# Scan with gate: the end-of-block state copied by ScalarE ahead of its next write to the bank, in place of VectorE

**Trace summary.** The page is one execution under the profiler, slowest core; times in us unless marked ns, Lnnn a source line. Parts: engine busy times, 40 slices in busy tenths (PEclk is TensorE's granted clock), DMA queues, the critical chain, the costliest instruction groups (busy, mean ns, idle before and its releaser), DMA issues.

```text
span 2562.9 us, 39364 instructions
## 1 busy us (share of the span) xinstructions
PE 2384.6 (93%) x13764; PEld 1973.4 (77%) x13764; DVE 1955.8 (76%) x3118; ACT 1652.3 (64%) x2656; POOL 1186.6 (46%) x748
## 2 busy tenths in 40 slices
PE   6777889799999999799799999999999999999997
PEld 5777878799999999588576877768777687776876
DVE  5786755466666665367798998989989889898996
ACT  6544532455555555366678778787787777877774
POOL 1112253111011112531476776767667677676774
PEclk8889999899999999799899999999999999999999
DMA  8414334466656665352464555645656456555563
GB/s 281 99 35 104 75 103 128 160 209 212 210 199 214 206 213 175 111 166 90 149 207 149 196 192 190 200 158 192 199 186 200 156 195 204 174 196 162 190 205 112
DMA packets 240868, 435.89 MB, mean 170 GB/s; under 512 B 35137, under 2 KB 122881, under 8 KB 240658
## 3 DMA queue, kind: packets, MB, share of 16 engines
q1 hardware_dynamic: 234514, 416.37, 50.9%
q0 software_dynamic: 6144, 16.79, 2.1%
HBM read 355.44 MB, written 77.63 MB: 169 GB/s over the span
## 4 chain that ended last, share of the span: by engine, by line
PE 60%; DVE 19%; ACT 9%; issue 8%; DMA 2%; POOL 1%; SPq 1%; another core or an unknown queue 1%; POOLq 0%; DVEq 0%; ACTq 0%
PE pb L1535 14%; PE pb L1509 13%; DVE pb L1981 9%; PE pb L2285 4%; PE pb L2290 4%; PE pb L934 4%; PE pb L2184 4%; DVE UU L1987 3%; PE pb L2311 2%; PE pb L2253 2%; PE pb L2209 2%; PE pb L2267 2%; PE pb L2272 1%; PE pb L2200 1%; DVE Y L546 1%
## 5 line engine op out<-in xcount | busy, mean ns | idle before, releaser
L1913 POOL TENSOR_TENSOR UU<-dx,BB 128x1024 f32<-128x1024 f32 x256 | 608.3, 2390 | 267.9 <-PE pb L2184 267.8
L2112 ACT ACTIVATE pb<-dt,al 128x512 f32<-128x512 f32 x512 | 341.5, 686 | 200.7 <-DVE UU L1987 199.5
L1428 DVE TENSOR_TENSOR HL<-HF,HH 128x512 fp32r<-128x512 f32 x248 | 195.6, 789 | 270.3 <-ACT HH L1333 261.7
L1329 ACT ACTIVATE HF<-pb,BU 128x512 f32<-128x512 f32 x248 | 170.9, 689 | 312.4 <-PE pb L1509 281.5
L1987 DVE TENSOR_TENSOR UU<-pb,CC 128x512 f32<-128x512 f32 x512 | 351.3, 686 | 20.1 <-DMA CC<-bcd 1.9
L1981 DVE TENSOR_TENSOR_SCAN pb<-pb,hs,UU 128x512 f32<-128x512 f32 x256 | 328.3, 1283 | 33.6 <-POOL UU L1913 11.8
L1981 DVE TENSOR_TENSOR_SCAN pb<-pb,UU 128x512 f32<-128x512 f32 x256 | 312.8, 1222 | 42.6 <-ACT pb L2112 28.8
L1535 PE MATMUL pb<-W2h,HH 128*128 128x256 f32 x992 | 289.0, 291 | 6.2 <-issue 6.2
L1535 PE MATMUL pb<-W2h,HL 128*128 128x256 f32 x992 | 281.7, 284 | 4.5 <-issue 4.5
L1535 PE MATMUL pb<-W2l,HH 128*128 128x256 f32 x992 | 281.9, 284 | 4.1 <-issue 4.1
L1283 POOL TENSOR_TENSOR clo_b<-craw_b,chi_b 128x1024 fp32r<-128x1024 f32 x22 | 68.2, 3100 | 468.8 <-ACT chi_b L1341 468.8
(11 more groups left out here) (311 smaller groups left out, 4855.2 us busy)
## 6 DMA issues: line engine op xcount, KB each, us to landing
WH<-fhd SPq DMA_DIRECT2D x176, 512.0 KB, 3.4
BB<-bcd SPq DMA_DIRECT2D x256, 256.0 KB, 4.9
CC<-bcd SPq DMA_DIRECT2D x256, 256.0 KB, 4.8
raw<-in_w1a SPq DMA_DIRECT2D x23, 1024.0 KB, 5.0
raw<-in_w2a SPq DMA_DIRECT2D x23, 1024.0 KB, 7.8
xg<-zt SPq DMA_DIRECT2D x23, 512.0 KB, 8.3
TM<-xg SPq DMA_DIRECT2D x23, 512.0 KB, 8.6
yg<-YO SPq DMA_DIRECT2D x23, 512.0 KB, 3.1
```

The lines of the kernel that those rows point to most:

```text
L1329: e.activation(HF[q % 2][:], wbank("h", q)[:], ACT.Silu, bias=BU[i][:, it:it + 1]).then_inc(s_hf, 1)
L1428: e.tensor_tensor(HH[q % 4][1][:], HF[q % 2][:], HH[q % 4][0][:].bitcast(F32), ALU.subtract).then_inc(s_hl, 1)
L1913: e.tensor_tensor(ubuf(n)[:], dx[p][:], BB[n % 4][:].rearrange("p (a m) -> p a m", a=1).to_broadcast([P, 2, 512]), ALU.mult).then_inc(p_u. ...
L2112: e.activation(abank(n, c)[:], dt[p][:, c, :], ACT.Exp, scale=al1[:, 2 * p + c, s:s + 1]).then_inc(c_a.sem, 1)
```

**Timings so far.**

| what | value |
|---|---|
| three runs, us | 2565.87 median, 2559.61 to 2566.51 |
| the profiled execution: time, span | 2564.67 us, 2562.9 us |
| busy over the whole span: PE, DVE, ACT, POOL | 93%, 76%, 64%, 46% |
| stretch 1901 to 2051 us: busy of 150 us, PE, DVE, ACT, POOL | 148.39, 136.55, 115.04, 104.80 |
| stretch 2051 to 2201 us: the same | 148.94, 133.08, 115.15, 104.43 |
| chain of waits from 1300 to 2500 us, scan (DVE L1981) | 16.7% |
| the same, multiplication by C (DVE L1987) | 5.7% |
| the same, exponential (ACT L2112) | 2.5%, its table loads 2.1% |
| the 256 copies (DVE L1986) | 157 to 161 ns each, first at 1250.8 us, last at 2385.8 us |

**Reference program.**

```python
xs = silu(conv(in_proj(x)))                       # 512 channels
dt = softplus(dt_r @ dt_proj_w + dt_proj_b)
a  = exp(dt[..., None] * A)                       # 16 states per channel
u  = dt[..., None] * Bv[:, :, None, :] * xs[..., None]
h_t = a_t * h_(t-1) + u_t                         # scan over time, per channel and state
y  = einsum('btis,bts->bti', h, C) + xs * D_skip
out = x + (y * silu(z)) @ out_proj * silu(ffn(x))
```

**Modification.** VectorE's copy of the last column goes. ScalarE makes it instead, in its own order: when it is about to write a bank again, after the wait that says the bank is free, it copies column 511 to `hs` if the bank's content was of an even block, waits until that copy is done, and then writes the exponential.

```diff
                         e.wait_ge(*v_sc.at((p, s, c), blk))
-                        if blk % 2 == 0:
-                            e.tensor_copy(hs[:, 2 * i + c:2 * i + c + 1], h_[:, 511:512]).then_inc(c_hs.sem, 1)
                         e.tensor_tensor(uu[:, c, :], abank(n, c)[:], CC[n % 3][:], ALU.mult).then_inc(v_mu.sem, 1)
...
                             k = 2 * n + c - 3
                             if k >= 0:
                                 e.wait_ge(*afree(n, c))
+                            if k >= 0 and k // 64 % 2 == 0:
+                                last = abank(n, c)[:, 511:512]
+                                e.activation(hs[:, k % 64:k % 64 + 1], last, ACT.Copy).then_inc(c_hs.sem, 1)
+                                e.wait_ge(*c_hs.at((*su[k // 2 % 32], k % 2), k // 128))
                             e.activation(abank(n, c)[:], dt[p][:, c, :], ACT.Exp, scale=al1[:, 2 * p + c, s:s + 1]).then_inc(c_a.sem, 1)
```

**Outcome.** The edit hardly moved the run time (+0.28%).

The changed kernel took 2571.7 us (median) against 2565.8 us before; the ratio is 1.0028, 95% interval 1.0019 to 1.0036. It is slower by about 5.9 us, a little under 0.3%. The chip has a slower state, and the one run that fell in it (3659.7 us, of the kernel that makes each copy twice) is left out of every time and ratio.

A forecast was written before the change was run, and what follows sets the result against it. PE was taken to set most of the pace, DVE second. About 4 us of DVE's relief against 5 to 10 us of added waits for ACT, nearly cancelling, left about 2 us lost: 2568 us, range 2554 to 2584.

The forecast's parts named there:

- the two opposing effects: Even blocks: DVE gains by losing 256 copies, ACT loses by making them; nearly cancel, about 2 us lost.
- VectorE's relief: Between scan and multiplication in even blocks: DVE gains 18 us at most, about 4 us reaching the end.
- The price of a copy on ScalarE: ACT's 256 small copies: 0.2 to 0.27 us each with start and wait, 51 to 69 us in all.
- What of it shows: Where DVE already waits for exponentials: half in even blocks, growing two to three copies each, costing DVE 5 to 10 us.
- ScalarE's idle share: Even blocks: some 17 us of copies mostly hide, since ACT has about 35 us idle in 150.
- The table load behind the copy: Ahead of ACT's exponential: a table load may come to lie behind the copy and its wait; no size given.
- What bounds the stage: Last stage: PE, busy 148.4 of 150 us, sets most of the pace; DVE is second bound, ACT has slack.
- The other side: Even blocks paced by DVE, exponentials ahead, over half of 18 us arrives: about 2555 us; chance 0.22 for over 0.3% faster.

**Why the prediction was right, and which of its terms was mis-sized.**

The forecast was 2568 us, 2 us slower than before and within 0.3%, in the range 2554 to 2584 us. The kernel took 2571.7 us against 2565.8 us (ratio 1.0028). The direction and the two opposing effects were right; the loss was put at a third of what it was. That it still came out within 0.3% is by a hair: the interval of the ratio, 0.19% to 0.36%, reaches over that line.

**The main cause.** The numbers here are of the stretch from the first scan to the last, 1285.0 us before and 1291.3 us after, since single executions differ by several us ahead of it. ScalarE makes 256 small copies ahead of its exponentials in the even blocks. Each holds up what stands behind it by 0.19 us, 49 us in all, and 10 us of that reach the end, as longer waits of VectorE for ScalarE (56.7 us before, 74.8 us after): with ScalarE's copies added to a kernel that has no copies at all, the stretch grew by 10.4 us, and with them added to the kernel before, by 10.2 us. What comes back is the relief of VectorE, about 4 us: with the copies left out altogether the stretch was 4.1 us shorter than before. 10.4 less 4.1 is 6.3 us, the loss of the changed kernel. The times say the same more coarsely: 2560.6 us with no copies, 2567.3 us for the kernel before beside it, 2575.0 us with copies on both engines.

**VectorE's relief: right in size, by luck.** It was said that VectorE gains 0.07 us a copy, 18 us in all, of which about 4 us reach the end. It gained 0.067 us from scan to scan (1.93 to 1.86 us at best), 17 us in all, and 4.1 us reached the end. The 22% by which it was scaled, the share of the scan and the multiplication in the chain of waits, came out well, but no run shows that a gain scales by that share, and the rest was lost otherwise. By the trace with no copies 6.5 us went into longer waits for ScalarE, 3.9 us into waits for the rows of C that a transfer brings, 2.0 us into a longer subtraction.

**The price of a copy on ScalarE: near.** The estimate was 0.2 to 0.27 us with the start and the wait, 51 to 69 us in all, and 17 us in an even block, which is the upper end of that. Measured were 0.19 us from a copy's start to the start of what stands behind it, 48.7 us in all, 12 us a block.

**What of it shows: this is the mis-sized term.** It was put at 5 to 10 us: of the 40.1 us in 19 waits of the scan for its exponential, half should lie in even blocks and grow by two to three copies each. By those numbers it is 4 to 8 us (9.5 waits, two to three times 0.2 to 0.27 us). The 4 us of relief taken off the 5 to 10 us that were stated leave 1 to 6 us, of which 2 were taken. Measured were 10.2 to 10.4 us for the term. The step took only the waits that were there and let them grow, and these are the smaller part. From the kernel with no copies to the changed one, which differ by ScalarE's copies and by what is in `hs`, the 19 waits of the scan grew by 2.1 us; 17 new waits of the scan brought 5.8 us, and VectorE's other waits for ScalarE 3.7 us, 11.6 us together. Those others are the pieces of the feed-forward gate, the halves of z, and the subtraction that splits the network's input into two parts. From the kernel before to the changed one, where VectorE also comes sooner, the scan's old waits (13 of the 19 in even blocks) grew by 5.8 us, 18 new ones brought 6.3 us, and the others 6.4 us. The new waits, by which the scan now waits for ScalarE 36 times in place of 19, come where ScalarE had no idle time for long: in the even blocks they have 3 to 8 copies between them and its last idle time, at the start of the odd blocks 12. So every earlier copy of such a busy run counts, not only those next to the wait. That these runs arise where several table loads and the activations of dt and of the gate come together is read from the timeline; no run moved those.

**ScalarE's idle share: no guard.** It was said that 17 us a block would mostly hide in about 35 us of idle time. Four fifths of the 49 us did hide. But with each copy made twice, the second set cost 25.6 us of its 50, half, though ScalarE was then still idle for 24 of 169 us in an even block (35 of 161 before the change, 28 of 162.5 after). The loss grows with the dose, and the mean idle share doesn't tell where it sets in.

**The table load behind the copy: no effect seen.** It was said that a table load ahead of the exponential may come to lie behind the copy and its wait. In 48 cases the table load does come right behind a copy. In none of them was ScalarE idle ahead of the copy, so the load never waited for a bank that it had not waited for before; there are 94 loads ahead of exponentials in both traces. It is later by the copy's 0.18 us and no more.

**What bounds the stage.** It was said that TensorE sets most of the pace, being busy for 148.4 of 150 us. The runs say otherwise for changes of this size: 11.6 us more of VectorE's waits for ScalarE made the stretch 10.4 us longer (no copies against the changed kernel), and 25.5 us more made it 25.6 us longer (copies once against twice). An added wait of VectorE for ScalarE came through to the end nearly in full. In the changed kernel itself it didn't, 18.1 us of them against 6.3, since there VectorE also had less to do. TensorE showed 2384.6 us busy before and 2389.2 us with the copies made twice, where the span was 31 us longer.

**The other side.** The strongest way to a faster kernel was that the exponentials stay ahead of their scans, with over half of VectorE's 18 us arriving and 2555 us. They don't stay ahead: the scan waits for them 36 times. And even with no copy on either engine the kernel gains only 0.3%.

**What to carry to other kernels.**

Work taken off an engine is worth only what isn't lost in the waits that come next, here 4 of 17 us; work put on a partner is paid where that partner is behind, here 10 of 49 us, whatever its mean idle time. Look in the timeline for the places where one engine already waits for the other, and count all instructions that the partner has had since it was last idle, not only those beside the wait. A small operation that ScalarE need not wait for cost less here, 6.0 in place of 10.4 us, though it also read another memory.

**What the runs showed of the hardware.**

VectorE's subtraction XBl = XB - XBh (128x1024, all three operands in SBUF) took 1.5 us in some blocks and 1.9 to 2.2 us in others, and the difference is GpSimd. Timeline, kernel before:

```profile
1676.85 4.76 POOL L1913 TENSOR_TENSOR UU<-dx,BB 128x1024 f32<-128x1024 f32 x2 [1.32 <-PE pb L2184]
...
1681.18 1.52 DVE L2011 TENSOR_TENSOR XBl<-XB,XBh 128x1024 fp32r<-128x1024 f32 x1 [0.45 <-ACT XBh L2117]
```

Changed kernel, the same block, GpSimd and then VectorE:

```profile
1671.12 4.78 POOL L1913 TENSOR_TENSOR UU<-dx,BB 128x1024 f32<-128x1024 f32 x2 [1.05 <-PE pb L2186]
```

```profile
1675.09 1.90 DVE L2009 TENSOR_TENSOR XBl<-XB,XBh 128x1024 fp32r<-128x1024 f32 x1 [0.72 <-ACT XBh L2119]
```

Before, GpSimd's multiplication ends at 1681.61 us, 0.43 us into the subtraction, and 1.09 us remain. After, it ends at 1675.90 us, 0.81 us into it, and again 1.09 us remain. In all 42 subtractions behind the first scan in the six traces a GpSimd instruction runs at their start, and the part after its end is 1.08 or 1.09 us, with overlaps of 0.41 to 1.14 us. So the subtraction made no headway while GpSimd's instruction ran. The Trainium skill ("SBUF — State Buffer", section "Terms") says of the port pair that VectorE and GpSimd share that one instruction holds it for its whole length and the other fully blocks; for this subtraction the traces agree, with 1.09 us left each time. The scans, whose operands lie one in PSUM and one in SBUF, show nothing of it: in the kernel before, 61 of the 256 scans of even blocks ran from start to end beside one GpSimd instruction and took 1.22 to 1.23 us, as long as the others (1.21 to 1.23). The effect is part of the relief that VectorE lost: with no copies on either engine the eight subtractions took 15.7 us in total, 2.0 us more than before. It isn't the cause of the slowdown, since that kernel is faster than before.
